# q.bk of all heads from one product of xt1 with w_wq times bk, prepared by GpSimd

## The chip, the cores and the metric

The kernel runs on the 8 cores of one Trainium2 chip. Cores 2b and 2b + 1 work on batch b, each on 128 of its 256 rows of x, and no core waits for another. The time is the device time of the slowest core in microseconds (us). Of the kernel before there are three timed runs and one profiled execution.

## The reference

A decoder layer on x of shape (4, 256, 128): self-attention, cross-attention to a context of 1601 rows per batch, and a gated feed-forward. Both attentions have 16 heads of 64. All is in 32-bit floats.

```python
x = x + _L0_attn_ref(_layernorm(x, axis=-1), P_q, P_k, P_v, P_o)
x = x + _L0_xattn_ref(_layernorm(x, axis=-1), ctx, ctx, Wq, bq, Wk, bk, Wv, bv, Wo, bo, ln_gamma, ln_beta)
x = x + _L0_ffn_ref(_layernorm(x, axis=-1), w_gate, w_up, w_down)
...
# in _L0_xattn_ref
q = (query @ Wq + bq).reshape(b, sq, N_HEAD, KEY_DIM)
k = (key @ Wk + bk).reshape(b, key.shape[1], N_HEAD, KEY_DIM)
v = (value @ Wv + bv).reshape(b, value.shape[1], N_HEAD, VALUE_DIM)
scores = jnp.einsum('bqhd,bkhd->bhqk', q, k) / TEMP
attn = jax.nn.softmax(scores, axis=-1)
```

bq and bk are drawn with spreads of 0.293 and 0.8, so they can't be left out.

## The kernel before

The program is written out by hand, one block of instructions per engine, with semaphores between the engines; the order in the code is the order in which each engine works. SP only issues loads, in the order of its block, and all of them run through one queue on the 16 DMA engines.

**Self-attention (to about 30 us).** `self_q` and `self_k` project x to queries and keys, `logits(g)` computes the logits of four heads, DVE takes maxima (`maxima_self`), ScalarE the exps (`exps_self`), and GpSimd multiplies queries and keys for the diagonal (`qk_prod`, L311). `turn_self` and `project_self` end with the sum x1 in `ps_s`. Then x1 is normalised: DVE computes mean and variance, GpSimd the inverse root `rstd` (`inverse_root(2)`, L282), DVE `xn1` (L986), and TensorE transposes it (L597) to `xt1`.

**Cross-attention (30 to 143 us).** The scores of head h are q_h . (K_h + bk_h). The kernel folds w_wk into the queries: `fold_queries` computes qf = w_wk q for groups of heads, and `scores(u, c)` multiplies it with the raw context (`ctx_hi`, `ctx_lo`, an upper and a lower part in a 32-bit format that TensorE reads faster; `split_context` on GpSimd computes the lower part). For the first pair of heads the product `w_qk` of w_wq and w_wk is formed beforehand: for that TensorE transposes the first block of w_wq (L452) and ScalarE copies it to `wq_turned`. The part of the scores that comes from bk, q_h . bk_h, is one number for a query and a head. It belongs in the bias of the exp: `bk_share` computes it on TensorE from `q_c` (the queries of a pair of heads, turned, bq added) and `bk_heads` (bk, one head to a column), for heads 0 to 7 in the first stage and 8 to 15 two heads later. DVE's `copy_share` stores it as `t_bk` and `t_bk8`. Sixteen heads are then worked off in a loop: scores of head u + 1, transposition of the exps of head u (`turn`), product with the context rows (`weigh`).

Sides of the work: the biases (`bias_got`), `fold_values` (product of w_wv and w_wo), `bv_wo` (bias of the values, on GpSimd), `round_keys` on ScalarE and the lower part of the keys on GpSimd, and the scaling of the three feed-forward weights from integers (`gate_w`, `up_w`, `down_w`, last on GpSimd).

The few lines around the change on GpSimd, all in its block:

```python
            pool.wait_ge(bias_got, 48)
            ...
            pool.tensor_copy(bk_heads[DK:P, :, 1], bk_c[DK:P, :]).then_inc(bk_done, 1)
            pool.wait_ge(bk_done, 1)

            split_context(0)
            inverse_root(2)
            split_context(1)
```

## Time and profile before

| what | value |
|---|---|
| median of the 3 timed runs (lowest, highest) | 154.86 us (154.67, 154.88) |
| profiled execution, its own time | 156.34 us |
| its slowest core, span | core 3, 154.7 us |
| spans of all cores | 151.2 to 154.7 us |
| mean granted TensorE clock, core 3 | 0.989 |
| TensorE matmuls busy, core 3 | 144.7 us (94% of the span) |
| DVE, ScalarE, GpSimd busy, core 3 | 105.1, 94.4, 23.5 us |
| loads | 6.96 MB, nearly all in the first 35 us |

The span is the time from a core's first to its last instruction; the execution's own time has 1.64 us around it. In the rows below "PE" is TensorE, "ACT" ScalarE, "POOL" GpSimd, "SPq" the queue that SP's loads are issued on. Brackets at the end of a timeline's row give how long the engine sat idle before the instruction and what it waited for.

### The profile page before, as it was taken

How to read it: one execution, taken by the hardware profiler on the slowest of the kernel's cores; microseconds unless marked ns; L12 is line 12 of the kernel's file. 1: busy time of each engine (PE TensorE's matmuls, PEld its weight loads, DVE VectorE, ACT ScalarE, POOL GpSimd, SP SyncE). 2: the span in 40 equal slices, each digit the busy share in tenths (PEclk: the TensorE clock that was granted, in tenths of full speed). 3: DMA queues.
4: the chain of work that ended last, by engine and by line, in shares of the span. 5: the costliest groups of instructions: out<-in, count | busy, mean ns of one | idle time of the engine just before them, and what ended most of it. 6: DMA issues, size and time to landing. Idle time of an engine off the chain costs nothing.

```text
span 154.7 us, 3656 instructions; the slowest of 8 cores (151.2 to 154.7 us)
## 1 busy us (share of the span) xinstructions
PE 144.7 (94%) x1058; PEld 128.0 (83%) x1058; DVE 105.1 (68%) x303; ACT 94.4 (61%) x269; POOL 23.5 (15%) x37
## 2 busy tenths in 40 slices
PE   6795997999989999999999999999999999999883
PEld 6673683989868899989989989999999998999452
DVE  1333396537888698896976878778778697544632
ACT  0132478478967865848568587495685866845050
POOL 2503050579884000000000000000000000000000
PEclk9999699999999999999999999999999999999999
DMA  3599998450000000000000000000000000000000
GB/s 102 81 325 304 262 313 195 45 170 0 0 0 2 4 0 0 4 2 0 0 6 0 0 0 4 0 0 6 2 0 0 0 4 0 0 4 2 0 0 17
DMA packets 7136, 7.18 MB, mean 46 GB/s; under 512 B 781, under 2 KB 5966, under 8 KB 7118
## 3 DMA queue, kind: packets, MB, share of 16 engines
q1 hardware_dynamic: 7118, 6.96, 16.4%
q8 instruction: 9, 0.15, 0.4%
q14 instruction: 9, 0.07, 0.1%
HBM read 6.89 MB, written 0.07 MB: 45 GB/s over the span
## 4 chain that ended last, share of the span: by engine, by line
PE 81%; DMA 7%; DVE 4%; issue 3%; SPq 2%; ACT 2%; DVEq 0%; ACTq 0%
PE ps_zy L563 21%; PE ps_t L553 15%; PE ps_s L540 9%; PE ps_s L544 7%; PE ps_s L541 7%; DMA w_wq<-in_wq 7%; PE ps_s L380 3%; PE ps_s L563 3%; PE ps_s L410 2%; PE ps_zy L588 2%; SPq L237 2%; PE ps_zy L520 1%; DVE w_vo L917 1%; PE ps_s L479 1%; ACT w_vo L739 1%
## 5 line engine op out<-in xcount | busy, mean ns | idle before, releaser
L809 ACT ACTIVATE pt_hi<-ps_t 128x512 fp32r<-128x512 f32 x64 | 32.5, 516 | 29.7 <-PE ps_t L553 29.3
L1023 DVE TENSOR_REDUCE mx<-ps_s 128x1 f32<-128x288 f32 (+1 forms) x64 | 35.3, 570 | 14.0 <-PE ps_s L544 13.9
L1051 DVE TENSOR_TENSOR pt_lo<-ps_t,pt_hi 128x512 fp32r<-128x512 f32 x64 | 36.2, 581 | 4.0 <-ACT pt_hi L809 3.8
L798 ACT ACTIVATE probs<-ps_s,ebias 128x512 f32<-128x512 f32 (+1 forms) x64 | 37.5, 595 | 0.5 <-DVE ebias L1042 0.4
L553 PE MATMUL ps_t<-ident,probs 128*128 128x128 f32 (+1 forms) x208 | 32.5, 273 | 0.8 <-DVE pt_lo L1051 0.7
L553 PEld LDWEIGHTS ps_t<-ident,probs 128*128 128x128 f32 (+1 forms) x208 | 25.0, 140 | 4.2 <-issue 2.0
L563 PE MATMUL ps_zy<-pt_hi,keys_hi 128*128 128x256 f32 (+1 forms) x91 | 26.9, 296 | 0.0
L563 PE MATMUL ps_zy<-pt_hi,keys_lo 128*128 128x256 f32 (+1 forms) x91 | 25.7, 283 | 0.0
L563 PE MATMUL ps_zy<-pt_lo,keys_hi 128*128 128x256 f32 (+1 forms) x91 | 25.7, 282 | 0.0
L540 PE MATMUL ps_s<-ctx_hi,qf_hi 128*128 128x288 f32 (+1 forms) x64 | 25.4, 397 | 0.2 <-ACT probs L798 0.2
L544 PE MATMUL ps_s<-ctx_hi,qf_lo 128*128 128x288 f32 (+1 forms) x64 | 22.1, 345 | 0.0
L541 PE MATMUL ps_s<-ctx_lo,qf_hi 128*128 128x288 f32 (+1 forms) x64 | 22.0, 344 | 0.0
L563 PEld LDWEIGHTS ps_zy<-pt_lo,keys_hi 128*128 128x128 f32 (+1 forms) x91 | 17.3, 190 | 0.6
L563 PEld LDWEIGHTS ps_zy<-pt_hi,keys_hi 128*128 128x128 f32 (+1 forms) x91 | 17.1, 188 | 0.6
L563 PEld LDWEIGHTS ps_zy<-pt_hi,keys_lo 128*128 128x128 f32 (+1 forms) x91 | 17.1, 188 | 0.0
L540 PEld LDWEIGHTS ps_s<-ctx_hi,qf_hi 128*128 128x128 f32 x64 | 12.1, 188 | 1.9 <-issue 0.8
L544 PEld LDWEIGHTS ps_s<-ctx_hi,qf_lo 128*128 128x128 f32 x64 | 12.0, 188 | 1.4
L798 ACT ACTIVATION_READ_ACCUMULATOR probs<-ps_s,ebias 128x1 f32 x64 | 13.1, 205 | 0.0
L541 PEld LDWEIGHTS ps_s<-ctx_lo,qf_hi 128*128 128x128 f32 x64 | 12.2, 190 | 0.1
L739 ACT ACTIVATE w_vo<-w_vo,nmx 128x256 f32<-128x256 f32 x16 | 7.9, 495 | 2.9 <-DVE nmx L917 2.9
L907 DVE COPY probs<-ps_s 128x512 f32<-128x512 f32 x4 | 2.8, 692 | 7.1 <-PE ps_s L410 7.1
L386 PE MATMUL ps_t<-fill 128*128 128x128 bf16 x55 | 5.0, 269 | 1.5 <-DVE fill L896 1.5
(174 smaller groups left out, 193.6 us busy)
## 6 DMA issues: line engine op xcount, KB each, us to landing
ctx_raw<-in_ctx_t SPq DMA_DIRECT2D x1, 800.5 KB, 11.0
keys_raw<-in_ctx_k SPq DMA_DIRECT2D x1, 768.0 KB
w_pq<-in_pq SPq DMA_DIRECT2D x2, 256.0 KB, 5.1
w_pk<-in_pk SPq DMA_DIRECT2D x2, 256.0 KB, 7.0
w_pv<-in_pv SPq DMA_DIRECT2D x1, 512.0 KB, 8.8
w_wq<-in_wq SPq DMA_DIRECT2D x1, 512.0 KB, 10.1
w_po<-in_po SPq DMA_DIRECT2D x1, 512.0 KB, 12.2
w_wk<-in_wk_t SPq DMA_DIRECT2D x1, 512.0 KB, 7.8
```

Source lines behind the costliest of these rows:

```text
L380: pe.matmul(bank, ident_b[:, :], blank[:, :], start=True, stop=True)
L386: pe.matmul(ps_t[1][:, 0:P], fill[:, :], fill[:, :], start=True, stop=True)
L540: pe.matmul(dst, qf_hi[:, u, :], ctx_hi[:, keys], start=True, stop=False)
L541: pe.matmul(dst, qf_hi[:, u, :], ctx_lo[:, keys], start=False, stop=False)
L544: pe.matmul(dst, qf_lo[:, u, :], ctx_hi[:, keys], start=False, stop=True).then_inc(s_mm, 1)
L553: mm = pe.transpose(ps_t[g % 2][0:n, (i % 4) * P:(i % 4 + 1) * P], probs[:, u % 2, i * P:i * P + n], ident[:, :])
L563: return pe.matmul(z, c[0:n, i, :], pt[0:n, j % 2, i, :, :].rearrange("p a n -> p (a n)"), start=first, stop=last)
L739: act.activation(turned_sign, turned_sign, ACT.Exp, bias=nmx[:, i:i + 1], scale=-1.0, accum_out=sums_s[:, i:i + 1]).then_inc(es_done, 1)
L798: act.activation(probs[:, u % 2, CUTS[c]:CUTS[c + 1]], ps_s[:, c, 0:w], ACT.Exp, bias=ebias[:, u:u + 1], scale=TEMP, accum_out=sums[:, u, ...
L809: act.activation(hi, src, ACT.Copy).then_inc(pthi_done, 1)
L1023: return dve.tensor_reduce(mx[:, u, c:c + 1], ps_s[:, c, 0:chunk_width(c)], AX.X, ALU.max)
L1051: dve.tensor_tensor(lo, src, hi.bitcast(F32), ALU.subtract).then_inc(ptlo_done, 1)
```

## The change

- **Product with bk.** SP loads bk once more, as one row of 1024 repeated for all partitions, right behind w_wq (`bk_all`, 512 KB, kept in the room of the feed-forward weights, which are one tile `ffn_w` now). GpSimd multiplies it with w_wq and adds the 64 columns of each head in six halving steps. TensorE then has q . bk of all 16 heads from one matmul of `xt1` with these 16 columns, and a second adds the share of bq . bk (`b_prod`, summed over partitions by `ones`). `copy_share` is called once, for all heads, and no longer at head 8.
- **Order.** The transposition of w_wq's block stands behind `logits(1)` on TensorE, its copy behind eight exps on ScalarE, and the exp of the diagonal one exp earlier. `round_keys(0)` stands behind the second `copy_vo`. `ones` is set earlier. The scaling of the feed-forward weights waits for `bk_share`.

```diff
+        b_prod, bq_heads = sb("b_prod", [P, 2, NP]), sb("bq_heads", [P, 2])
...
+        ffn_w = sb("ffn_w", [P, 2 * HID + HT * D])
+        gate_w, up_w = ffn_w[:, 0:HID], ffn_w[:, HID:2 * HID]
+        down_w = ffn_w[:, 2 * HID:].rearrange("p (c d) -> p c d", d=D)
+        bk_all = ffn_w[:, 0:HV].rearrange("p (a r c) -> p a r c", a=2, c=NP)
...
             load(wq_got, w_wq[:, :], wq)
+            load(bkall_got, ffn_w[:, 0:HV], bk_t.rearrange("r c -> (r c)").partition_broadcast(P))
             load(ctx_got, ctx_raw[:, 0:SK], ctx_t)
...
-            then(pool.tensor_copy(bk_heads[0:DK, :, 0], bk_c[0:DK, :]))
-            pool.tensor_copy(bk_heads[DK:P, :, 1], bk_c[DK:P, :]).then_inc(bk_done, 1)
+            then(pool.tensor_tensor(b_prod[0:DK, 0, :], bk_c[0:DK, :], bq_c[0:DK, :], ALU.mult))
+            pool.tensor_tensor(b_prod[DK:P, 1, :], bk_c[DK:P, :], bq_c[DK:P, :], ALU.mult).then_inc(bk_done, 1)
             pool.wait_ge(bk_done, 1)
+
+            pool.wait_ge(wq_got, 16)
+            pool.wait_ge(bkall_got, 16)
+            then(pool.tensor_tensor(bk_all, bk_all, w_wq[:, :].rearrange("p (c a r) -> p a r c", a=2, r=DK), ALU.mult))
+            rest = DK // 2
+            while rest:
+                ins = pool.tensor_tensor(bk_all[:, :, 0:rest, :], bk_all[:, :, 0:rest, :], bk_all[:, :, rest:2 * rest, :],
+                                         ALU.add)
+                rest //= 2
+                if rest:
+                    then(ins)
+            ins.then_inc(wqbk_done, 1)
+            pool.wait_ge(wqbk_done, 1)
 
             split_context(0)
             inverse_root(2)
             split_context(1)
...
+            pool.wait_ge(t_mm, 1)
             pool.wait_ge(ffn_got, 48)
...
             logits(0)
-            pe.wait_ge(wq_got, 16)
-            pe.transpose(ps_t[0][:, 0:P], w_wq[:, 0:P], ident[:, :]).then_inc(wqt_mm, 1)
             self_k(2)
             self_k(3)
             logits(1)
+            pe.wait_ge(wq_got, 16)
+            pe.transpose(ps_t[0][:, 0:P], w_wq[:, 0:P], ident[:, :]).then_inc(wqt_mm, 1)
...
+            def bk_share(bank):
+
+                pe.wait_ge(wqbk_done, 1)
+                pe.matmul(bank[:, 0:H], xt1[:, :], bk_all[:, :, 0, :], start=True, stop=False)
+                pe.matmul(bank[:, 0:H], ones[:, :], b_prod[:, :, :].rearrange("p a c -> p (a c)"), start=False,
+                          stop=True).then_inc(t_mm, 1)
...
             pe.wait_ge(qflo_done, 1)
-            bk_share(0, 4, ps_t[0][:, :])
+            bk_share(ps_t[0][:, :])
...
                     if u == 1:
-                        pe.wait_ge(qflo_done, 5)
-                        bk_share(4, NP, ps_z)
-                    if u == 1:
+                        pe.wait_ge(qflo_done, 4)
                         fold_queries(5)
...
+            exps_self(0, 8)
             act.wait_ge(wqt_mm, 1)
             act.activation(wq_turned[:, :], ps_t[0][:, 0:P], ACT.Copy).then_inc(wqt_cp, 1)
-            exps_self(0, 14)
+            exps_self(8, 13)
             act.wait_ge(gap_done, 1)
             act.activation(e_diag[:, :], gap[:, :], ACT.Exp).then_inc(ediag_done, 1)
-            exps_self(14, H)
+            exps_self(13, H)
```

GpSimd's instructions from the biases on, before the change; `bq_heads` and `bk_heads` are the biases by head, L318 is `split_context` and `rstd` the inverse root for xn1:

```order
L325 COPY bq_heads<-bq_c 64x1 x2
L326 COPY bk_heads<-bk_c 64x8
L327 COPY bk_heads<-bk_c 64x8
L318 TENSOR_TENSOR ctx_lo<-ctx_raw,ctx_hi 128x578
L282 TENSOR_TENSOR rstd<-var,nhalf 128x1
L318 TENSOR_TENSOR ctx_lo<-ctx_raw,ctx_hi 128x1024
```

And the same stretch of the changed kernel, where `ffn_w` holds the row of bk, then its product with w_wq, then the sums:

```order
L330 COPY bq_heads<-bq_c 64x1 x2
L331 TENSOR_TENSOR b_prod<-bk_c,bq_c 64x8
L332 TENSOR_TENSOR b_prod<-bk_c,bq_c 64x8
L337 TENSOR_TENSOR ffn_w<-ffn_w,w_wq 128x1024
L340 TENSOR_TENSOR ffn_w<-ffn_w 128x2x256
L340 TENSOR_TENSOR ffn_w<-ffn_w 128x2x128
L340 TENSOR_TENSOR ffn_w<-ffn_w 128x2x64
L340 TENSOR_TENSOR ffn_w<-ffn_w 128x2x32
L340 TENSOR_TENSOR ffn_w<-ffn_w 128x2x16
L340 TENSOR_TENSOR ffn_w<-ffn_w 128x2x8
L323 TENSOR_TENSOR ctx_lo<-ctx_raw,ctx_hi 128x578
L286 TENSOR_TENSOR rstd<-var,nhalf 128x1
```

Seven operations of GpSimd have come between the biases and the first part of the context, and so ahead of `rstd`.

TensorE's instructions from the first half of the self-attention keys (L410) on, before the change; L423 are the logits:

```order
L410 MATMUL ps_s<-xt,w_pk 128x256 x4
L402 MATMUL ps_t<-xt,w_pq 128x128 x4
L423 MATMUL ps_zy<-probs,qs 128x256 x4
L452 MATMUL ps_t<-ident,w_wq 128x128
L410 MATMUL ps_s<-xt,w_pk 128x256 x4
L423 MATMUL ps_s<-probs,qs 128x256 x8
```

And the same stretch of the changed kernel, where the keys are L428 and the logits L441:

```order
L428 MATMUL ps_s<-xt,w_pk 128x256 x4
L420 MATMUL ps_t<-xt,w_pq 128x128 x4
L441 MATMUL ps_zy<-probs,qs 128x256 x4
L428 MATMUL ps_s<-xt,w_pk 128x256 x4
L441 MATMUL ps_s<-probs,qs 128x256 x4
L473 MATMUL ps_t<-ident,w_wq 128x128
L441 MATMUL ps_s<-probs,qs 128x256 x4
```

The transposition of w_wq's block, which waits for the load of w_wq, has moved behind the second half of the keys and the logits of heads 4 to 7.

## Rows read from the trace of the kernel before

**Rows 1.** Spans and granted TensorE clock by core.
```profile
core 0: 153.1 us, clock 0.998
...
core 3: 154.7 us, clock 0.989
core 4: 152.7 us, clock 1.000
```

**Rows 2.** Timeline of TensorE on core 3: start, us, instruction, idle before.
```profile
14.62 0.30 PE L452 MATMUL ps_t<-ident,w_wq 128*128 128x128 f32 x1 [1.80 <-DMA w_wq<-in_wq]
14.76 3.64 PE L410 MATMUL ps_s<-xt,w_pk 128*128 128x256 f32 x8
...
30.22 1.16 PE L367 MATMUL ps_s<-w_wo,w_wv 64*128 64x128 f32 x16
...
31.80 0.30 PE L597 MATMUL ps_t<-ident,xn 128*128 128x128 f32 x1
```

**Rows 3.** Stretches of core 3: us, TensorE busy, granted clock, DMA share, GB/s.
```profile
15.00:18.40 3.40, 3.40 (x10) 0.53 0.98 282
26.00:30.00 4.00, 3.65 (x29) 1.00 0.53 57
```

**Rows 4.** Timeline of TensorE on core 0.
```profile
14.75 0.30 PE L452 MATMUL ps_t<-ident,w_wq 128*128 128x128 f32 x1 [1.32 <-DMA w_wq<-in_wq]
...
30.23 0.30 PE L597 MATMUL ps_t<-ident,xn 128*128 128x128 f32 x1
```

**Rows 5.** Timeline of GpSimd on core 3.
```profile
20.81 0.49 POOL L325 COPY bq_heads<-bq_c 64x1 f32<-64x1 f32 x2 [0.20 <-DMA bv_c<-in_bv_t]
...
21.75 0.19 POOL L327 COPY bk_heads<-bk_c 64x8 f32<-64x8 f32 x1
28.05 1.72 POOL L318 TENSOR_TENSOR ctx_lo<-ctx_raw,ctx_hi 128x578 fp32r<-128x578 f32 x1 [6.10 <-DVE ctx_hi L926]
30.65 0.55 POOL L282 TENSOR_TENSOR rstd<-var,nhalf 128x1 f32<-128x1 f32 x1 [0.88 <-DVE var L879]
31.75 2.36 POOL L318 TENSOR_TENSOR ctx_lo<-ctx_raw,ctx_hi 128x1024 fp32r<-128x1024 f32 x1 [0.55 <-POOL rstd L282]
...
34.64 1.90 POOL L336 TENSOR_TENSOR bv_wo<-w_wo,bv_c 128x1024 f32<-128x1024 f32 x1 [0.21 <-POOL ones L334]
36.68 2.74 POOL L340 TENSOR_TENSOR bv_wo<-bv_wo 128x512 f32<-128x512 f32 x3
```

**Rows 6.** Durations of L340 on core 3, ns: shortest, median, longest.
```profile
L340 POOL TENSOR_TENSOR bv_wo<-bv_wo x3: 457/727/1266, 36.7 to 39.0; 128x512 f32<-128x512 f32 x1, 128x256 f32<-128x256 f32 x1, 128x128 f32<-128x128 f32 x1
```

**Rows 7.** Loads of core 3: size, us from issue to landing.
```profile
w_wv<-in_wv_t SPq DMA_DIRECT2D x1, 512.0 KB, 10.8
...
gamma_all<-in_gamma SPq DMA_DIRECT2D x1, 64.0 KB, 8.2
```

**Rows 8.** Timeline of GpSimd on core 0.
```profile
19.62 0.49 POOL L325 COPY bq_heads<-bq_c 64x1 f32<-64x1 f32 x2 [0.56 <-DMA bv_c<-in_bv_t]
...
29.09 0.55 POOL L282 TENSOR_TENSOR rstd<-var,nhalf 128x1 f32<-128x1 f32 x1 [0.88 <-DVE var L879]
```

**Rows 9.** Issues of SP on core 3: start, us.
```profile
15.31 2.54 SPq L237 DMA_DIRECT2D w_wv<-in_wv_t  x1
```

**Rows 10.** Timeline of TensorE on core 3 around the two bk_share (L527).
```profile
36.31 0.95 PE L527 MATMUL ps_t<-bk_heads,q_c 128*128 128x2 f32 x8
...
39.53 0.48 PE L540 MATMUL ps_s<-ctx_hi,qf_hi 128*128 128x512 f32 x1
...
49.60 0.95 PE L527 MATMUL ps_zy<-bk_heads,q_c 128*128 128x2 f32 x8
...
51.77 0.47 PE L540 MATMUL ps_s<-ctx_hi,qf_hi 128*128 128x512 f32 x1
```

**Rows 11.** Timeline of ScalarE on core 3: ends of two exps.
```profile
39.18 0.20 ACT L798 ACTIVATION_READ_ACCUMULATOR probs<-ps_s,ebias 128x1 f32 x1
...
51.44 0.19 ACT L798 ACTIVATION_READ_ACCUMULATOR probs<-ps_s,ebias 128x1 f32 x1
```

More of the change, by code:

```diff
@@ L79, in decoder_layer @@
         head_win = sb("head_win", [P, P + H])
-        bk_heads, bq_heads = sb("bk_heads", [P, NP, 2]), sb("bq_heads", [P, 2])
+        b_prod, bq_heads = sb("b_prod", [P, 2, NP]), sb("bq_heads", [P, 2])
         wq_turned, w_qk, kq_bias = sb("wq_turned", [P, P]), sb("w_qk", [P, 2, P]), sb("kq_bias", [P, 2])
@@ L85, in decoder_layer @@
         w_vo = sb("w_vo", [P, H, D])
-        gate_w, up_w = sb("gate_w", [P, HID]), sb("up_w", [P, HID])
-        down_w = sb("down_w", [P, HT, D])
+        ffn_w = sb("ffn_w", [P, 2 * HID + HT * D])
+        gate_w, up_w = ffn_w[:, 0:HID], ffn_w[:, HID:2 * HID]
+        down_w = ffn_w[:, 2 * HID:].rearrange("p (c d) -> p c d", d=D)
+        bk_all = ffn_w[:, 0:HV].rearrange("p (a r c) -> p a r c", a=2, c=NP)
         ctx_hi, ctx_lo = sb("ctx_hi", [P, SKP], F32R), sb("ctx_lo", [P, SKP], F32R)
@@ L139, in decoder_layer @@
         blank_done = sem("blank_done")
+        bkall_got, wqbk_done = sem("bkall_got"), sem("wqbk_done")
         ones_done, pad_done, bk_done, bv_done = sem("ones_done"), sem("pad_done"), sem("bk_done"), sem("bv_done")
@@ L300, in _ @@
             pool.wait_ge(ones_done, 1)
-            then(pool.memset(bk_heads[:, :, :], 0.0))
+            then(pool.memset(b_prod[:, :, :], 0.0))
+            then(pool.memset(ones[:, :], 1.0))
             then(pool.memset(bq_heads[:, :], 0.0))
@@ L332, in _ @@
             split_context(1)
-            then(pool.memset(ones[:, :], 1.0))
             pool.wait_ge(wo_got, 16)
@@ L522, in fold_queries @@
                 mm.then_inc(qf_mm, 1)
-            def bk_share(first, last, bank):
-                for p in range(first, last):
-                    mm = pe.matmul(bank[:, 2 * (p - first):2 * (p - first) + 2], q_c[:, p, :], bk_heads[:, p, :],
-                                   start=True, stop=True)
-                mm.then_inc(t_mm, 1)
+            def bk_share(bank):
[3 more added lines that the diff above has]
+                          stop=True).then_inc(t_mm, 1)
             def scores(u, c):
@@ L571, in weigh @@
                         pe.wait_ge(qflo_done, 5)
-                        pe.wait_ge(t_done, 2)
                         pe.wait_ge(keys_split, len(KEY_PARTS))
@@ L760, in _ @@
             copy_vo(0, 4, 1)
-            act.wait_ge(keys_got, 32)
-            round_keys(0)
             def cross_bias(p, src):
@@ L787, in _ @@
             copy_vo(4, NP, 1)
+            act.wait_ge(keys_got, 32)
+            round_keys(0)
             round_keys(1)
@@ L1011, in query_rest, with copy_share @@
                     dve.tensor_tensor(lo, src, hi.bitcast(F32), ALU.subtract).then_inc(qflo_done, 1)
-            def copy_share(k, first, last, bank):
-                dve.wait_ge(t_mm, k + 1)
-                heads = slice(2 * first, 2 * last)
-                share = bank[:, 0:2 * (last - first)]
-                dve.tensor_copy(t_bk[:, heads], share)
-                dve.tensor_scalar(t_bk8[:, heads], share, TEMP, None, ALU.mult).then_inc(t_done, 1)
+            def copy_share(share):
+                dve.wait_ge(t_mm, 1)
+                by_head = share.rearrange("p (a c) -> p c a", a=2)
+                dve.tensor_copy(t_bk[:, :].rearrange("p (c a) -> p c a", a=2), by_head)
+                dve.tensor_scalar(t_bk8[:, :].rearrange("p (c a) -> p c a", a=2), by_head, TEMP, None,
+                                  ALU.mult).then_inc(t_done, 1)
             def maximum(u, c):
@@ L1032, in exp_bias @@
                 dve.wait_ge(dve_step, third)
-                if u == 8:
-                    dve.wait_ge(t_done, 2)
                 three = mark(first_maxima(u))
                 if u == 0:
-                    copy_share(0, 0, 4, ps_t[0][:, :])
+                    copy_share(ps_t[0][:, 0:H])
                     dve.wait_ge(t_done, 1)
@@ L1099, in _ @@
                     query_rest(4)
-                if u == 1:
-                    copy_share(1, 4, NP, ps_z)
                 if u == 2:
```

## The prediction

> **What bounds the kernel now.** I read the list of cores first. The time is that of the slowest core, and the cores differ: 153.1, 154.7 and 152.7 us on cores 0, 3 and 4 [rows 1]. Then TensorE's timeline in the first 32 us, where the change acts. On core 3 TensorE stands still for 1.80 us until w_wq has landed, with only one transposition of it wanted and the second half of the self-attention keys queued behind [rows 2]. The clock then falls to the lower of its two levels, 1.2 GHz: the stretch from 15.0 to 18.4 us was granted 0.53 [rows 3], so 3.4 x (1 - 0.53) = 1.6 us are lost there. Core 0 waits 1.32 us and keeps its clock [rows 4]. Behind this, TensorE's rows follow without idle time up to the transposition of xn1 (L597), at 31.80 us on core 3 and 30.23 us on core 0 [rows 2, 4]. From L597 to the end core 3 takes 154.7 - 31.8 = 122.9 us and core 0 153.1 - 30.2 = 122.9 us: whatever moves L597 moves the end by as much. So the question is when xn1 is ready, and xn1 needs `rstd`, which GpSimd computes after split_context(0) [rows 5].
>
> The profiled execution took 156.34 us, 1.64 more than its span, and 1.48 more than the median of 154.86. Its slowest core is the one that lost 1.6 us of clock; core 0's span plus 1.64 is 154.7, so the timed runs look like core 0. I keep both.
>
> **Part 1: the transposition of w_wq goes behind logits(1).** It removes the wait (1.80 us and 1.6 us of clock on core 3, 1.32 us on core 0), since self_k(2), self_k(3) and logits(1) now stand ahead of it. ScalarE's copy of it stands after eight exps instead of ahead of the first. It still comes ahead of values(0), and the last four heads wait for the sixteenth exp as before, so I give it nothing. By itself this part would let core 3 reach L597 at 31.80 - 1.80 - 1.6 = 28.4 us and core 0 at 28.9 us.
>
> **Part 2: the product with bk.** GpSimd now does, between the loads of the biases and split_context(0):
> - two copies and two products of 64x8. The four operations there now run from 20.81 to 21.94 us [rows 5]; the two products read one operand more, so 1.3 us with the semaphore behind them.
> - the product of 1024 elements per partition. The nearest rows are L318 with 2.36 us (two full operands) and L336 with 1.90 us (one operand repeated) [rows 5]. I take 2.36, and 0.15 for the semaphore: the three additions of L340 take 2.74 us, of which 1.27 + 0.73 + 0.46 = 2.45 are their own [rows 5, 6], so 0.15 lies behind each.
> - six additions of 512, 256, 128, 64, 32 and 16. The first three are 2.45 us [rows 6]; on the same line (2.1 ns an element and 0.19 us) the others are 0.32, 0.25 and 0.22. With five times 0.15 and 0.2 for the last semaphore: 4.2 us.
>
> Product and additions together are 6.7 us. Bounds: 6.2 with the product at 1.90; for the stride of 128 elements in w_wq, which no row has, 7.9 with it at one and a half times 2.36. The Trainium skill (GPSIMD Engine Reference, "Performance pitfalls for Q7 kernels") says that a read with a step over 8 bytes costs about 2.9 cycles an element instead of 1.9. By that, as an estimate, the product is some 0.85 us longer and the block 7.5 us. That speaks against the change, and no row here can show it.
>
> **Part 3: the load.** bk as a row for all partitions is 512 KB in SP's queue, behind w_wq and ahead of the context, po, the biases, w_wk, w_wo, w_wv and the keys. The queue is full there: the DMA engines were busy 0.98 of the time at 282 GB/s [rows 3]. 524,288 bytes at that rate are 1.86 us, by which everything behind lands later. Lower bound: 1.1 us, if the repeated row is read a little faster than weights. Upper bound: the three row loads of this kind (bo, gamma, beta, 64 KB each, queued behind w_wv and the keys [rows 7]) fall mostly in 26 to 30 us, where only 57 GB/s were moved [rows 3]; 512 KB at that rate are 9.2 us. Counted in rows of the destination instead (128 each, like w_wq), they would cost about 1.2 us apiece there. I take 1.86, the row of a load with 4 KB to a partition.
>
> What is late by it: GpSimd waits for the biases already now (0.20 us idle until bv_c on core 3, 0.56 on core 0 [rows 5, 8]), so its block starts 1.86 us later. w_wv lands at 15.31 + 10.8 = 26.1 us [rows 7, 9] and then at 28.0; fold_values, at 30.22 now and at 26.8 without the stall [rows 2], would wait 1.2 us, inside the longer wait for xn1 that follows. If that cover were gone, this 1.2 us would be on the path.
>
> **The sum up to L597, core 3.** 20.81 + 1.86 + 1.3 + 6.7 = 30.7 us: split_context(0) starts, now at 28.05. It takes 1.72 and 0.2 behind it: `rstd` starts at 32.6 us instead of 30.65 [rows 5], 1.9 us later, in spite of the 3.4 us that part 1 gave. Core 0: 19.62 + 1.86 + 1.3 + 6.7 + 1.92 = 31.4 us instead of 29.09 [rows 8], 2.3 us later. GpSimd used to idle 6.10 us ahead of split_context(0) and then wait 0.88 us for DVE [rows 5]; the block and the later load fill both and more.
>
> TensorE meanwhile has nothing to do from about 29.5 us (fold_values(4, 6) done) to L597 at 33.7 us on core 3. That is over 4 us, and 1.80 us sufficed on core 3 for the lower clock. I count one such fall again, 1.6 us, since the same kind of small matmuls follows.
>
> **Part 4: what TensorE saves.** Each of the two bk_share took 0.95 us [rows 10]; one is left with half the matmuls, 0.5 us. That is 1.4 us less work, but nearly nothing on the path. Behind the first, TensorE starts scores(1, 0) at 39.53 us, and this waits for ScalarE's exp of the same bank, ended at 39.18 + 0.20 = 39.38 us [rows 10, 11]; that exp goes back through the bias to DVE's maxima, not to this work. Behind the second, scores(3, 0) at 51.77 us waits for an exp that ended at 51.44 + 0.19 = 51.63 us in the same way. So each can give 0.1 us at most. The rounding of the first keys, moved behind the copies of w_vo, takes up idle time of ScalarE ahead of round_queries(2), and may cost that 0.1 again. I take -0.1 us for all; if the exps were no cover, it would be -1.4 us.
>
> **Sum.** Core 3: 154.7 + 1.9 + 1.6 - 0.1 = 158.1 us, plus 1.64 = 159.7, against 156.34 of that execution. Core 0: 153.1 + 2.3 + 1.6 - 0.1 = 156.9, plus 1.64 = 158.5, against 154.86. The slowest core is now the one whose biases land last, between these two. I say **159.0 us**, 2.7% slower than the median.
>
> **The rivals.**
> - No fall of the clock. Core 0's 1.32 us of idle did not cause one, and much longer waits are all that changed. Then 159.0 - 1.6 = 157.4 us. For it: a wait in two pieces (w_wv, then xn1) may hold the clock up.
> - The other side, faster: GpSimd's block fits. Core 3 then gains the stall. It decides at load plus block: `rstd` at 30.65 needs 30.65 - 20.81 - 1.3 - 1.92 = 6.6 us, against my 8.5; to gain all of the stall it takes 3.2 us. Against it: even my low bounds give 1.1 + 6.2 = 7.3. If it did fit, core 4, which has no stall and 152.7 us, would set the time: 152.7 - 0.1 + 1.64 = 154.2 us.
> - No change: a block and load around 6 us, slowest core near where it was, 154.9 us.
> - The repeated row is read slowly. At 57 GB/s the load takes 9.2 us, 7.3 more than I count, and biases, w_wk and all are later by it: 166 us; half-way, 162 us. For it: the low rate while the three row loads run. Against it: a row of 4 KB spreads the reads over eight times the addresses. The Trainium skill (DMA: Bandwidth & Descriptors, "Latency and other measured facts") reports that streams whose rows lie a large power of two apart drop to half their rate, and guesses at memory channels met in lock-step; all partitions reading one row are in lock-step too. By half the rate the load would be 3.7 us and the time 160.9 us, an estimate; whether it holds here no row shows.
>
> **How the numbers follow.** Forecast, 0.62. No fall of the clock, 0.16. Slow row, 0.11. Fits, 0.06. No change, 0.05. The range reaches from 156.1 (no fall, low bounds of load and block: 157.4 - 0.8 - 0.5) to 162.5 us (half-way slow row). It leaves out the faster case, no change and the slowest rows, 0.2 together. A measurement of this kernel tells about 0.2% from no change. Faster by more than that: 0.06, within it: 0.05, slower: 0.89.
>
> **What would show it.** GpSimd: no idle time between the biases and split_context(0); the product near 2.4 us, the six additions near 4.2 with their waits; `rstd` at 31 to 33 us on every core, and its wait on DVE gone. TensorE: no wait for w_wq, idle for 2 to 5 us ahead of the transposition of xn1, put down to DVE, and the granted clock near 0.5 behind it. L597 to the end still 122.9 us, or 1.6 more with the fall. SP: w_wk and w_wv some 1.9 us later. The prediction is wrong if GpSimd's small operations cost much less than their line of rows, or the biases land before 19 us on every core.

## The result, and the profile after

| | kernel before | changed kernel |
|---|---|---|
| median of five runs | 154.88 us (154.67 to 155.22) | 164.14 us (162.93 to 165.14) |
| ratio to before, 95% interval | | 1.060 [1.057, 1.063] |
| profiled execution | 156.34 us | 165.14 us |

The change costs 9.3 us. 159.0 us was forecast, with 156.1 to 162.5 as its range: the sign was right and the size was not. (Ratios, here and below, leave out the executions in which one die ran at a lower clock, or that took over 1.5% more than the fastest of the same kernel; the medians of the experiments have them in.)

I read the cores first. They were within 3.5 us of one another before, and are 8 us apart now [rows 1]:

```profile
core 0: 161.3 us, clock 0.977
...
core 3: 161.4 us, clock 0.979
...
core 6: 163.5 us, clock 0.967
core 7: 155.5 us, clock 0.989
```

Core 6 sets the time. Its GpSimd timeline (start, us, instruction, idle before and what ended it) is the place where the change acts, and answers to [rows 5, 8]:

```profile
16.31 1.28 POOL L316 TENSOR_TENSOR probs<-qs,probs 128x512 f32<-128x512 f32 x1 [2.70 <-DVE probs L923]
24.76 0.83 POOL L330 COPY bq_heads<-bq_c 64x1 f32<-64x1 f32 x2 [7.17 <-DMA bv_c<-in_bv_t]
...
26.55 2.86 POOL L337 TENSOR_TENSOR ffn_w<-ffn_w,w_wq 128x1024 f32<-128x1024 f32 x1 [0.27 <-POOL b_prod L332]
29.90 3.96 POOL L340 TENSOR_TENSOR ffn_w<-ffn_w 128x512 f32<-128x512 f32 x6 [0.50 <-POOL ffn_w L337]
34.06 1.40 POOL L323 TENSOR_TENSOR ctx_lo<-ctx_raw,ctx_hi 128x578 fp32r<-128x578 f32 x1 [0.20 <-POOL ffn_w L340]
35.67 0.55 POOL L286 TENSOR_TENSOR rstd<-var,nhalf 128x1 f32<-128x1 f32 x1 [0.20 <-POOL ctx_lo L323]
36.42 2.34 POOL L323 TENSOR_TENSOR ctx_lo<-ctx_raw,ctx_hi 128x1024 fp32r<-128x1024 f32 x1 [0.20 <-POOL rstd L286]
```

Three things are to be seen. GpSimd stands still for 7.17 us until the last of the three biases has landed, at 24.8 us, while the latest core before had them at 20.8 [rows 5]. Then biases, product, additions and the first half of ctx_lo follow one another, with no gap over 0.50 us, until `rstd` at 35.67 us. And the second half of ctx_lo, the last row, now starts 0.20 us behind `rstd`; in the kernel before 0.55 us lay between them [rows 5].

That last gap matters for VectorE, which computes xn1 in it. First the row of xn1 on core 3 of the kernel before, then core 6 of the changed kernel:

```profile
31.30 0.35 DVE L986 TENSOR_SCALAR xn<-x,mv,rstd 128x128 f32<-128x128 f32 x1 [0.60 <-POOL rstd L282]
```

```profile
36.33 2.52 DVE L1002 TENSOR_SCALAR xn<-x,mv,rstd 128x128 f32<-128x128 f32 x1 [8.20 <-POOL rstd L286]
```

The same instruction takes 2.52 us instead of 0.35, on all eight cores. It ends at 38.85 us, 0.09 us behind the 2.34 us of ctx_lo on GpSimd. So the two do not run beside each other: xn1 waits until GpSimd is through. The Trainium skill (SBUF — State Buffer, "SBUF: two separate sides") says that a VectorE instruction in one of its two-port modes, or with two inputs in SBUF, shares one pair of ports with GpSimd, that whichever of the two starts first holds the pair for its whole instruction, and that the other blocks fully. The trace agrees with that length of block, to a tenth of a microsecond. Who starts first does not follow from the recorded starts here: the row of xn1 begins 0.09 us ahead of GpSimd's, and it is xn1 that waits.

TensorE of core 6, against [rows 2]:

```profile
16.27 0.33 PE L473 MATMUL ps_t<-ident,w_wq 128*128 128x128 f32 x1
...
28.66 1.16 PE L385 MATMUL ps_s<-w_wo,w_wv 64*128 64x128 f32 x16 [0.94 <-DMA w_wv<-in_wv_t]
...
38.99 0.45 PE L614 MATMUL ps_t<-ident,xn 128*128 128x128 f32 x1 [8.72 <-DVE xn L1002]
```

The wait for w_wq is gone, as it is on every core. In its place there is one of 8.72 us for xn1 (2.1 to 8.7 us by core), and behind it the granted clock is at the lower level, 1.2 GHz. The stretches of core 6 (us; busy time of each engine; granted clock, DMA share, GB/s):

```profile
32.00:36.00 4.00, 0.00 (x0) 0.00 (x0) 0.00 (x0) 0.00 (x0) 3.02 (x7) 0.65 0.52 162
36.00:39.00 3.00, 0.01 (x1) 0.04 (x1) 2.52 (x1) 0.00 (x0) 2.59 (x3) 0.50 0.00 0
39.00:42.00 3.00, 3.00 (x16) 2.55 (x17) 0.40 (x2) 0.53 (x2) 2.86 (x2) 0.50 0.02 5
42.00:50.00 8.00, 7.78 (x52) 6.98 (x52) 5.57 (x15) 6.54 (x18) 4.67 (x5) 0.91 0.00 0
```

The core takes 163.5 - 39.0 = 124.5 us from the transposition of xn1 (now L614) to its end. The eight cores in a table, each number from a row like those above ("rest" is the span less the start of L614, "clock" the granted clock of the 6 us behind it):

| core | biases | `rstd` | L614 | idle before | clock | rest | biases before |
|---|---|---|---|---|---|---|---|
| 0 | 22.70 | 33.51 | 36.83 | 7.03 | 0.64 | 124.5 | 19.62 |
| 1 | 19.84 | 30.71 | 34.03 | 2.24 | 0.72 | 124.0 | 19.10 |
| 2 | 20.22 | 31.14 | 34.46 | 2.15 | 1.00 | 122.5 | 17.72 |
| 3 | 21.76 | 32.88 | 36.20 | 5.42 | 0.50 | 125.2 | 20.81 |
| 4 | 20.93 | 32.06 | 35.38 | 5.42 | 0.69 | 124.2 | 18.76 |
| 5 | 21.77 | 32.70 | 36.02 | 2.14 | 1.00 | 122.6 | 18.68 |
| 6 | 24.76 | 35.67 | 38.99 | 8.72 | 0.63 | 124.5 | 19.20 |
| 7 | 18.53 | 29.54 | 32.86 | 2.14 | 1.00 | 122.6 | 18.75 |

From the biases to `rstd` it is 10.8 to 11.1 us on every core, and from there 3.3 us to L614. The rest is 122.5 or 122.6 where the clock held and 124.0 to 125.2 where it fell. So the spread of the cores is that of the biases and of the clock. The last row of this section is the one bk_share that is left, on core 1 (L545, L546):

```profile
40.12 0.29 PE L545 MATMUL ps_t<-ffn_w,xt 128*128 128x16 f32 x2
40.26 0.37 PE L546 MATMUL ps_t<-b_prod,ones 128*128 128x16 f32 x2
```

### The profile page after: what moved, and what is told of

It is laid out like the page before. It is cut to its first block, busy times and chain, and to the rows that moved or that the text cites. A ratio compares the mean times of both kernels' runs of the same rounds, so it can differ in the third digit from the quotient of the medians.

```text
span 163.5 us, 3646 instructions; the slowest of 8 cores (155.5 to 163.5 us)
## 1 busy us (share of the span) xinstructions
PE 144.2 (88%) x1046; PEld 127.7 (78%) x1046; DVE 107.3 (66%) x301; ACT 94.3 (58%) x269; POOL 29.7 (18%) x44
## 4 chain that ended last, share of the span: by engine, by line
PE 66%; SPq 9%; POOL 6%; DMA 5%; issue 4%; DVE 4%; ACT 3%; POOLq 0%; DVEq 0%; ACTq 0%
PE ps_zy L581 20%; PE ps_t L571 13%; SPq L240 9%; PE ps_s L558 8%; PE ps_s L562 6%; PE ps_s L559 6%; DMA bv_c<-in_bv_t 5%; PE ps_s L398 3%; PE ps_s L581 3%; POOL ffn_w L340 2%; PE ps_zy L605 2%; POOL ffn_w L337 2%; DVE xn L1002 2%; DVE pt_lo L1065 1%; PE ps_s L529 1%
## 5 line engine op out<-in xcount | busy, mean ns | idle before, releaser
L825 ACT ACTIVATE pt_hi<-ps_t 128x512 fp32r<-128x512 f32 x64 | 32.5, 516 | 29.5 <-PE ps_t L571 29.1
L558 PE MATMUL ps_s<-ctx_hi,qf_hi 128*128 128x288 f32 (+1 forms) x64 | 25.5, 399 | 0.5 <-ACT probs L814 0.4
L581 PEld LDWEIGHTS ps_zy<-pt_lo,keys_hi 128*128 128x128 f32 (+1 forms) x91 | 17.3, 190 | 0.6
L614 PE MATMUL ps_t<-ident,xn 128*128 128x128 f32 x1 | 0.4, 447 | 8.7 <-DVE xn L1002 8.7
L1002 DVE TENSOR_SCALAR xn<-x,mv,rstd 128x128 f32<-128x128 f32 x1 | 2.5, 2516 | 8.2 <-POOL rstd L286 8.2
## 6 DMA issues: line engine op xcount, KB each, us to landing
ffn_w<-in_bk_t SPq DMA_DIRECT2D x1, 512.0 KB, 10.6
```

Source lines behind the costliest of these rows:

```text
L558: pe.matmul(dst, qf_hi[:, u, :], ctx_hi[:, keys], start=True, stop=False)
L581: return pe.matmul(z, c[0:n, i, :], pt[0:n, j % 2, i, :, :].rearrange("p a n -> p (a n)"), start=first, stop=last)
L825: act.activation(hi, src, ACT.Copy).then_inc(pthi_done, 1)
L1002: dve.tensor_scalar(xn1[:, :], x1[:, :], mv[:, 0, 0:1], rstd[:, 0:1], ALU.subtract, ALU.mult).then_inc(xn_done, 1)
```

## The experiments

The theory after the result had four parts: xn1 blocked by ctx_lo (2.2 us), biases that land later than by the bytes of the load, a block that is some 1 us longer than counted, and the fall of the clock. Each run below takes one away or makes it alone.

### 1. GpSimd waits for xn1

The changed kernel with one wait more:

```
             inverse_root(2)
+            pool.wait_ge(xn_done, 1)
             split_context(1)
```

> The changed kernel, and GpSimd waits for xn1 before the second split_context. Theory P (shared way into SBUF): xn1 took 2.52 us instead of 0.35 because GpSimd's split_context of 1024 elements ran at the same time; with the wait it takes 0.35 again, its transposition starts 2.2 us earlier on every core, and the time falls from 164.1 to 161.9 us. Theory Q (xn1 is slow for another reason, such as loads still landing or DVE's long idle time): xn1 stays at 2.5 us and the time at 164.1 us, or 0.3 more.

Measured: 162.2 us (161.55 to 164.3), ratio to before 1.045 [1.037, 1.052], against 1.060. The slowest core, 4, with GpSimd, VectorE and TensorE:

```profile
34.55 0.55 POOL L286 TENSOR_TENSOR rstd<-var,nhalf 128x1 f32<-128x1 f32 x1 [0.20 <-POOL ctx_lo L323]
35.76 2.35 POOL L323 TENSOR_TENSOR ctx_lo<-ctx_raw,ctx_hi 128x1024 fp32r<-128x1024 f32 x1 [0.66 <-DVE xn L1003]
```

```profile
35.21 0.34 DVE L1003 TENSOR_SCALAR xn<-x,mv,rstd 128x128 f32<-128x128 f32 x1 [7.50 <-POOL rstd L286]
```

```profile
35.70 0.45 PE L615 MATMUL ps_t<-ident,xn 128*128 128x128 f32 x1 [6.87 <-DVE xn L1003]
```

xn1 is back at 0.34 or 0.35 us on all cores, and L615 follows `rstd` by 1.15 us instead of 3.3 (1.40 on core 0). That is 2.2 us on nearly every core, and the ratio fell by 1.5% of 155 us, 2.3 us. What is left is still 7 us.

### 2. Three instructions more in GpSimd's idle time, in the kernel before

```
+            for n in range(3):
+                then(pool.memset(idle_room[:, n:n + 1], 0.0))
             pool.memset(ctx_raw[:, SK:SKP], 0.0).then_inc(pad_done, 1)
```

> The kernel before, with three memsets of one element added to GpSimd's stream where it idles at 8 us. Theory S: the 0.55 us gap of GpSimd between rstd and the second split_context in the kernel before is a hiccup at a fixed place of its instruction stream (0.50 us stands at the same count of instructions in the changed kernel, behind L337), and it let xn1 through first. Three more instructions move it away: the split then starts 0.20 us behind rstd, xn1 takes 2.5 us, and the time is 154.9 + 2.2 = 157.1 us, or 1.6 more with a fall of the clock. Theory T: xn1 is let through first for another reason: nothing changes, 154.9 us.

Measured: ratio 1.017 [1.008, 1.026], from two executions only (157.67, the profiled one, and 157.74 us), so the size is rough. GpSimd, VectorE and TensorE of core 0:

```profile
28.38 0.55 POOL L283 TENSOR_TENSOR rstd<-var,nhalf 128x1 f32<-128x1 f32 x1 [0.88 <-DVE var L882]
29.14 2.35 POOL L321 TENSOR_TENSOR ctx_lo<-ctx_raw,ctx_hi 128x1024 fp32r<-128x1024 f32 x1 [0.20 <-POOL rstd L283]
```

```profile
29.04 2.53 DVE L989 TENSOR_SCALAR xn<-x,mv,rstd 128x128 f32<-128x128 f32 x1 [0.60 <-POOL rstd L283]
```

```profile
31.71 0.30 PE L600 MATMUL ps_t<-ident,xn 128*128 128x128 f32 x1 [2.15 <-DVE xn L989]
```

Three tiny memsets at 8 us, when GpSimd has nothing to do, make the kernel some 1.7% slower: the gap behind `rstd` shrinks from 0.55 to 0.20 us on all cores, and xn1 is blocked on all of them. So the kernel before owed its 0.35 us to a gap in GpSimd's stream that stands at a place in the stream and not at a time. TensorE's wait of 2.15 us brought the lower clock on five of the eight cores (rest 124.3 us) and not on the other three (122.6 to 122.8).

### 3. The load alone, in the kernel before

```
             load(wq_got, w_wq[:, :], wq)
+            load(bkall_got, ffn_w[:, 0:HV], bk_t.rearrange("r c -> (r c)").partition_broadcast(P))
```

Nothing reads the row; the feed-forward weights later take its place in the tile.

> The kernel before with the load of the row of bk (512 KB) behind w_wq, and nothing that uses it. Theory: the loads behind land 1 to 2.5 us later; the biases stay covered by GpSimd's idle time, w_wv makes TensorE wait up to 2 us on the cores without a stall, which are not the slowest: 154.9 to 156.5 us. Rival (slow row): biases and w_wv land 5 us later or more, 158 us and above.

Measured: 156.76 us (154.83 to 171.14, 11 runs), ratio 1.005 [1.000, 1.009]; the profiled execution took 157.28 us. The row of the biases, then that of w_wv's first reader and that of the transposition of xn1 (L601), all on core 3 (compare [rows 5] and [rows 2]):

```profile
22.84 0.49 POOL L328 COPY bq_heads<-bq_c 64x1 f32<-64x1 f32 x2 [4.92 <-DMA bv_c<-in_bv_t]
```

```profile
29.05 1.26 PE L371 MATMUL ps_s<-w_wo,w_wv 64*128 64x128 f32 x16 [1.45 <-DMA w_wv<-in_wv_t]
...
31.10 0.48 PE L601 MATMUL ps_t<-ident,xn 128*128 128x128 f32 x1
```

The biases land at 19.9 to 23.3 us and on GpSimd it matters little: behind its small copies it still waits 1.39 us for VectorE's ctx_hi on core 3. On TensorE it matters on some cores. `fold_values` stands ahead of L601 and waits for w_wv, so that L601 starts 3.15 us behind `rstd` on core 3 and 4.28 on core 0, for 1.15 on the other six; core 0 is the slowest of this profile, with 155.6 us. So the load has two ways to the end: the late w_wv, up to 3 us on two of eight cores here, which the prediction named as what would be on the path if the wait for xn1 were no cover, and the late biases, once a block on GpSimd stands behind them.

### 4. The block ahead of the wait for the biases

The changed kernel; product and additions need only w_wq and the row of bk, so they move up:

```
+            pool.wait_ge(wq_got, 16)
+            pool.wait_ge(bkall_got, 16)
+            then(pool.tensor_tensor(bk_all, bk_all, w_wq[:, :].rearrange(...), ALU.mult))
+            ...                      # the six additions
             pool.wait_ge(bias_got, 48)
```

> The changed kernel with GpSimd's product and six additions ahead of its wait for the biases, not behind. Theory: the 8 us block runs from 17.7 to 25.6 us, where it waited for the biases; rstd at 28.5 us, xn1 still 2.5 us long, its transposition at 31.9 us on nearly all cores: 156.5 us, or 158.0 with the fall of the clock. Rival: other late loads (w_po, w_wv) hold the cores and the block's place matters little: 161 us or more.

Measured: 158.8 us (158.24 to 159.13), ratio 1.024 [1.017, 1.030]. Core 0, GpSimd and TensorE:

```profile
17.83 2.89 POOL L329 TENSOR_TENSOR ffn_w<-ffn_w,w_wq 128x1024 f32<-128x1024 f32 x1 [0.27 <-POOL probs L316]
...
28.47 0.55 POOL L286 TENSOR_TENSOR rstd<-var,nhalf 128x1 f32<-128x1 f32 x1 [0.20 <-POOL ctx_lo L323]
```

```profile
31.79 0.30 PE L614 MATMUL ps_t<-ident,xn 128*128 128x128 f32 x1 [2.65 <-DVE xn L1002]
```

The same work, started at 17.8 us on this core (19.5 on the last one) instead of behind biases that land at 18.5 to 24.8, puts `rstd` between 27.8 and 30.1 us, and 3.6% of the time is back. Six of the eight cores still lose their clock (rest 123.9 to 124.1 us, for 122.4 on the other two); 158.0 us was expected with such a fall. It was the place behind the biases that was dear, more than the block's length.

### 5. Part 1 of the change alone

The kernel before, with only the later transposition of w_wq, its copy behind eight exps, the exp of the diagonal one exp earlier and the later rounding of the first keys. TensorE's part of the edit:

```
-            pe.wait_ge(wq_got, 16)
-            pe.transpose(ps_t[0][:, 0:P], w_wq[:, 0:P], ident[:, :]).then_inc(wqt_mm, 1)
             self_k(2)
             self_k(3)
             logits(1)
+            pe.wait_ge(wq_got, 16)
+            pe.transpose(ps_t[0][:, 0:P], w_wq[:, 0:P], ident[:, :]).then_inc(wqt_mm, 1)
```

> The kernel before with part 1 of the change alone: transposition of w_wq behind logits(1), its copy behind eight exps, the first keys rounded behind the second copy of w_vo. No load, no block on GpSimd. If part 1 does what the prediction gave it (the wait of 1.3 to 1.8 us for w_wq goes and all behind it moves up until the transposition of xn1, at 28.5 to 29 us instead of 30.2 to 31.8), the time is 153.3 to 153.6 us. Rival: another wait takes its place (w_wv, which lands at 26 us, or rstd), and the time stays at 154.9. Second rival: the later copy of w_wq or the later keys cost something on ScalarE, 155.3 or more.

Measured: 153.29 us (153.01 to 154.35, 11 runs) against 154.42 of the kernel before in the same set, ratio 0.995 [0.993, 0.997]. Core 3, GpSimd and TensorE:

```profile
27.42 0.55 POOL L282 TENSOR_TENSOR rstd<-var,nhalf 128x1 f32<-128x1 f32 x1 [0.82 <-DVE var L880]
```

```profile
28.56 0.30 PE L597 MATMUL ps_t<-ident,xn 128*128 128x128 f32 x1
```

L597 starts at 28.1 to 28.7 us on all cores; 28.4 and 28.9 were forecast for cores 3 and 0. This part does what it was said to do, and this is the fastest kernel of the study.

### 6. Part 1 and the wait for xn1

The edit of run 5, and in GpSimd's part of the same kernel the wait for xn1 of run 1.

> As the kernel with part 1 alone, and GpSimd waits for xn1 before it begins the second half of ctx_lo. In the kernel before this wait should cost nothing and give nothing, since a gap of 0.55 us in GpSimd's stream let xn1 through by luck (xn1 takes 0.35 us there). With part 1 alone the gap's place in the stream is unchanged, so the same time as without the wait, 153.3 to 153.6 us. Rival: the gap hangs on time and not on the place in the stream; then part 1 alone shows an xn1 of 2.5 us and some 155.6 us, and this kernel is 2.2 us faster than it.

Measured: 154.3 us (153.16 to 170.59, 12 runs), ratio 0.998 [0.995, 1.000], spans of 151.0 to 151.5 us in the profiled execution as in run 5 (151.0 to 151.4). The median is 0.7 us above what was expected, but the executions of both kernels fall into a group near 153.3 us and one near 154.4, and the intervals overlap; xn1 takes 0.34 or 0.35 us in both. In run 5, without the wait, the gap behind `rstd` is still 0.54 us, though `rstd` stands 3.2 us earlier than before on core 3 and 2.1 us on core 0: it belongs to the place in the stream. The wait gives nothing here, and whether it costs some tenths of a microsecond is open; but with it the kernel does not hang on a gap.

### 7. TensorE kept busy ahead of xn1

The kernel of run 1, and on TensorE:

```
+            fillers(60)
             pe.wait_ge(xn_done, 1)
             pe.transpose(ps_t[0][:, 0:P], xn1[:, :], ident[:, :]).then_inc(xt_mm, 1)
```

> The changed kernel with GpSimd waiting for xn1, as in the first experiment, and 60 small bf16 products of no use on TensorE ahead of its wait for xn1 (some 4 us at 2.4 GHz), so that it does not stand still for 5 to 6 us there. If the fall of the granted clock behind the wait costs 1.6 us on the slowest core, the time is 160.6 us against 162.2, and the stretch behind the transposition is granted over 0.9. Rival: the time of the slowest core is set by the late biases alone and the products only delay xn1's transposition: 162.2 us or some tenths more.

Measured: 161.06 us (159.81 to 162.2), ratio 1.043 [1.038, 1.048]; by the ratio this is run 1 again (1.045). The sizes that each theory expected are not told apart by the time. The cores tell more. TensorE's rows on core 6, and the stretch behind them (us, busy time of each engine, granted clock), then the same of core 0:

```profile
29.14 3.52 PE L405 MATMUL ps_t<-fill 128*128 128x128 bf16 x60
34.47 0.30 PE L616 MATMUL ps_t<-ident,xn 128*128 128x128 f32 x1 [1.80 <-DVE xn L1004]
```

```profile
35.00:39.00 4.00, 4.00 (x33) 3.60 (x30) 2.07 (x6) 2.52 (x8) 3.77 (x2) 1.00 0.01 2
```

```profile
28.38 3.52 PE L405 MATMUL ps_t<-fill 128*128 128x128 bf16 x60
35.29 0.44 PE L616 MATMUL ps_t<-ident,xn 128*128 128x128 f32 x1 [3.39 <-DVE xn L1004]
```

```profile
35.00:39.00 4.00, 3.71 (x19) 3.30 (x20) 1.14 (x4) 0.73 (x2) 3.45 (x2) 0.50 0.00 0
```

On six cores the clock behind L616 was 2.4 GHz (five without idle time, core 6 with 1.80 us), and their rest is 122.4 to 122.6 us. On cores 0 and 4, whose xn1 came 3.39 and 2.78 us behind the last product of no use, it fell, and their rest is 125.2. So the fall goes with the idle time, and costs up to 2.7 us; but it was the late cores, which set the time, that the products did not reach. Nor are the products free: on cores 1, 2, 3 and 7 TensorE was still at them when xn1 was ready, and L616 stands 3.2 to 4.3 us behind `rstd` instead of 1.15.

### 8. Shorter bk_share in the kernel before

```
-                for p in range(first, last):
-                    mm = pe.matmul(bank[:, 2 * (p - first):2 * (p - first) + 2], q_c[:, p, :], bk_heads[:, p, :],
-                                   start=True, stop=True)
+                mm = pe.matmul(bank[:, 0:2 * (last - first)], q_c[:, first, :],
+                               bk_heads[:, first:last, :].rearrange("p c a -> p (c a)"), start=True, stop=True)
```

> The kernel before with each bk_share cut from four matmuls to one of eight columns (the shares of heads 2 and up of each four are computed from the wrong queries, so the output is another). TensorE does some 1.4 us less in all at the two places. If exps of ScalarE cover both places, as the prediction has it, the time falls by 0.1 to 0.2 us at most: 154.7 to 154.9. Rival: the two places are on the path, and it falls by 1.4 us, to 153.5.

Measured: 153.98 us against 154.42 in the same set, ratio 0.997 [0.995, 0.998], so 0.5 us less. The rest is 122.2 to 122.5 us on all cores, against 122.8 to 123.0 before. The place on core 3:

```profile
32.78 0.29 PE L526 MATMUL ps_t<-bk_heads,q_c 128*128 128x8 f32 x2
```

It takes 0.29 us at each place, for 0.95 [rows 10]. Of the 1.3 us that TensorE saves, 0.4 to 0.5 reach the end; 0.1 to 0.2 were expected. The exps cover two thirds of it, not all.

### 9. The changed kernel without the load

The load of the row is left out, and the product reads w_wq twice. The block keeps its size.

```
-            load(bkall_got, ffn_w[:, 0:HV], bk_t.rearrange("r c -> (r c)").partition_broadcast(P))
...
-            then(pool.tensor_tensor(bk_all, bk_all, w_wq[:, :].rearrange("p (c a r) -> p a r c", a=2, r=DK), ALU.mult))
+            then(pool.tensor_tensor(bk_all, w_wq[:, :].rearrange("p (a r c) -> p a r c", a=2, c=NP), w_wq[:, :].rearrange("p (c a r) -> p a r c", a=2, r=DK), ALU.mult))
```

> The changed kernel without the load of bk as a row; the product reads w_wq twice in its place (the same sizes and the same stride; the share of bk in the output is another). GpSimd's block stays whole. Theory A, the load costs more than its 1.86 us because it makes the biases land late and unevenly: without it they land as before (17.6 to 20.8 us), the block ends at 31.7 us at the latest, the transposition of xn1 stands near 20.8 + 10.9 + 0.65 + 2.5 + 0.15 = 35.0 us on the slowest core instead of 39.0, and the time falls by 3 to 4 us, to some 160.5 us. Theory B, the load is worth its bytes alone: 1.9 us less, 162.2 us. Theory C, the biases are late in the changed kernel for another reason, such as GpSimd or the order of the program: 164 us as before.

Measured: 159.44 us, ratio 1.028 [1.021, 1.034]. The slowest core of the profile, 1:

```profile
19.88 0.49 POOL L329 COPY bq_heads<-bq_c 64x1 f32<-64x1 f32 x2 [2.74 <-DMA bv_c<-in_bv_t]
...
30.42 0.55 POOL L285 TENSOR_TENSOR rstd<-var,nhalf 128x1 f32<-128x1 f32 x1 [0.30 <-DVE var L893]
```

```profile
33.74 0.30 PE L612 MATMUL ps_t<-ident,xn 128*128 128x128 f32 x1 [2.14 <-DVE xn L1000]
```

The biases land at 17.3 to 19.9 us, as before. 1.060 / 1.028 is 3.1%, 4.8 us: in this place the load is worth more than twice its 1.86 us of bytes, and more than the 3 to 4 us that I expected. Between the slowest cores of the two profiles (core 6 of the changed kernel, core 1 here) 5.7 us lie, and 4.9 of them are in when the biases land.

### 10. The same bytes from different rows

```
-            load(bkall_got, ffn_w[:, 0:HV], bk_t.rearrange("r c -> (r c)").partition_broadcast(P))
+            load(bkall_got, ffn_w[:, 0:HV], wq)
```

> The changed kernel with the same 512 KB into the same tile, but read from the 128 different rows of wq instead of 128 times from one row of bk (the share of bk in the output is another). If the repeated row is what makes the biases late, they land at 19 to 22 us and the time falls to 161 to 162 us. If it is the bytes and packets in front of the biases alone, they land as in the changed kernel, 18.5 to 24.7 us with a mean near 21.2, and the time is 164 us again.

Measured: 163.0 us (162.4 to 163.67), ratio 1.054 [1.048, 1.060], overlapping the 1.060 [1.057, 1.063] of the changed kernel. The biases land at 19.0 to 23.4 us, with a mean of 20.8; the slowest core, 5:

```profile
23.43 0.49 POOL L330 COPY bq_heads<-bq_c 64x1 f32<-64x1 f32 x2 [4.22 <-DMA bv_c<-in_bv_t]
```

The three profiles with the repeated row in the same kernel (changed kernel, runs 1 and 7) have means of 21.3, 20.9 and 21.3 us and latest cores at 24.8, 23.7 and 23.0. So at most some half a microsecond of the lateness is the repeated row's, and of the time 0.6% by the ratios, which the overlap of the intervals does not tell from nothing; the rest comes with the 512 KB in front of the biases.

### 11. Runs 4 and 1 together

The block ahead of the biases, with the edit of run 4, and the wait for xn1 of run 1.

> The kernel with the block ahead of the wait for the biases, and with GpSimd waiting for xn1 ahead of the second half of ctx_lo: the two halves of the explanation together. The block before the biases gave 158.8 us; the collision on xn1 was still in it on all cores with 2.2 us. If both are separate, 156.5 us. Rival: on the cores where TensorE did not stand still long the 2.2 us were covered, and it stays at 157.5 or more. In both cases it is not faster than the kernel before, since rstd stands at 28.4 us instead of 27.2 to 27.4 as with the new order alone.

Measured: 154.77 us, ratio 0.998 [0.994, 1.001]. Core 0, GpSimd and TensorE:

```profile
28.01 0.55 POOL L286 TENSOR_TENSOR rstd<-var,nhalf 128x1 f32<-128x1 f32 x1 [0.20 <-POOL ctx_lo L323]
```

```profile
29.16 0.30 PE L615 MATMUL ps_t<-ident,xn 128*128 128x128 f32 x1 [0.48 <-DVE xn L1003]
```

More than expected: from 1.024 to 0.998 is 2.6%, 4.0 us, for a wait on xn1 that itself gives 2.2 us. The other part is the clock. TensorE stands still for 0.17 to 0.48 us instead of mostly 2.65, no core loses its clock, and the rest is 122.4 to 122.6 us on all eight. All of the change is in this kernel, in another order, and it is as fast as the kernel before. It is not faster than part 1 alone (0.995 [0.993, 0.997], run 5), so nothing shows that the single bk_share pays for the block and the load.

### 12. The block in pieces

Product and two additions ahead of the biases, the four small additions behind split_context(1), and the wait for xn1:

```
+            ...                      # the waits for w_wq and the row, the product
+            then(add(32))
+            then(add(16))
             pool.wait_ge(bias_got, 48)
...
             split_context(0)
             inverse_root(2)
+            pool.wait_ge(xn_done, 1)
             split_context(1)
+            then(add(8))
+            then(add(4))
+            then(add(2))
+            add(1).then_inc(wqbk_done, 1)
```

> A version that tries to keep all of the change and lose nothing: product and the first two additions in GpSimd's idle time ahead of the biases, the four small additions behind the second half of ctx_lo, and GpSimd waiting for xn1 ahead of that half. The product begins at 17.8 us when the row has landed, 5.9 us with its two additions, then 1.4 us for the biases: split_context(0) starts at 25.1 us, against 24.4 to 24.9 with the new order alone. The sums are then ready at 33 us, and bk_share wants them at 36 or later. The transposition of xn1 should stand at 28.7 to 29 us, w_wv (landing at 28) may hold TensorE up for another us, and the single bk_share saves 0.4 us behind it: 153.3 to 154.5 us, about the new order alone. Rival: the 1.86 us that the row takes in the queue of loads and the later w_wv bring back a wait and a fall of the clock on the slowest core: 156 us or more.

Measured: 154.2 us (153.8 to 169.46, 10 runs), ratio 0.998 [0.995, 1.001]; the profiled execution took 154.02 us. Core 3, GpSimd and TensorE:

```profile
27.81 0.55 POOL L286 TENSOR_TENSOR rstd<-var,nhalf 128x1 f32<-128x1 f32 x1 [0.81 <-DVE var L899]
```

```profile
29.04 0.33 PE L618 MATMUL ps_t<-ident,xn 128*128 128x128 f32 x1
```

L618 stands at 28.3 to 29.9 us (28.7 to 29 expected, and up to one more where w_wv is late), `rstd` again waits for VectorE and not for GpSimd, and the rest is 122.3 to 122.6 us. The time is within the range expected and not below that of part 1 alone: 0.3 to 0.4 us are gained behind L618, but the latest core reaches it 1.2 us later than the latest of run 5. On core 2 the product could only begin at 19.0 us; on core 0 TensorE waited 0.94 us for w_wv.

## Why the prediction was wrong, point by point

**Part 1 was right.** The wait for w_wq went on all cores, and alone it brings L597 to 28.1 to 28.7 us (run 5; 28.4 and 28.9 forecast).

**Where the sum failed.** The forecast for core 3 and what the slowest core showed, in the terms of the sum:

| term | forecast | core 6 | difference |
|---|---|---|---|
| biases landed | 20.81 + 1.86 = 22.7 | 24.8 | +2.1 |
| biases to `rstd` | 1.3 + 6.7 + 1.92 = 9.9 | 10.9 | +1.0 |
| `rstd` to the transposition of xn1 | 1.15 | 3.3 | +2.2 |
| transposition to the end | 122.9 + 1.6 - 0.1 = 124.4 | 124.5 | +0.1 |
| span | 158.1 | 163.5 | +5.4 |

**The failed step is the third row: that xn1 follows `rstd` as before.** The prediction read 0.55 us between `rstd` and split_context(1) and took no note of what ran in it. "L597 at 33.7" carried over the 1.15 us from `rstd` to L597 unchanged, but these held only because of the gap. Runs 1 and 2 show it from both sides: ordering GpSimd behind xn1 gives 2.3 us back, and closing the gap in the kernel before costs 1.7%. No rival had this collision. With the collision taken away (run 1) the kernel takes 162.2 us, which the range still held.

**"Its block starts 1.86 us later" was mis-sized.** By the mean of the cores the biases are late by 2.2 us (21.3 against 19.1), near the 1.86. But the time is that of the slowest core, and in the five profiles with the 512 KB in front of the biases (changed kernel, runs 1, 3, 7, 10) the latest core has them at 23.0 to 24.8 us, in the six without (kernel before, runs 2, 5, 6, 8, 9) at 19.2 to 20.8. Run 9 prices the load at 3.1%, and run 3 at 0.5% where no block waits behind the biases. The rival of the slow row had the size and the wrong cause: behind w_wq the row itself landed at 5.9 + 10.6 = 16.5 us on core 6, 1.8 us behind w_wq, and different rows gave the same time within the noise (run 10). What spreads the biases is open: over the eight cores they lie 3.2 to 6.2 us apart in the five profiles with the load and 1.0 to 3.1 in the six without. On core 6 the last of them, bv_c, was issued at 16.06 us and took 8.6 us to land; in the kernel before it was 13.5 and 5.5.

**The block was 1.0 us longer.** On core 6 the operations on the biases took 1.8 us for 1.3 (1.44 on the other cores; on core 6 VectorE's casts of ctx_hi ran beside them until 25.54 us); the product 2.86 for 2.36, with 0.50 behind it where 0.15 was counted; the six additions 3.96 for 4.0 (4.25 to 4.50 on six of the other cores); split_context(0) 1.40 for 1.72, perhaps because those casts, which ran on beside it for 0.45 us in the kernel before, were over. `rstd` was said to stand at 31 to 33 us on every core and stood at 29.5 to 35.7. Between its bounds of 1.90 and 3.5 the product lies 0.5 above the value taken. I put that down to the stride, but no run has the product without it. The Trainium skill (GPSIMD Engine Reference, "Performance pitfalls for Q7 kernels") has 2.9 cycles an element for 1.9 in such a read, which made 0.85 us in the estimate; no more than 0.5 is measured, and the measurement decides.

**The fall of the clock was right in kind.** It was forecast once, at 1.6 us. Five of eight cores fell, by 1.5 to 2.7 us; core 6 lost about 2.0 (124.5 against 122.5). "No fall" was right for three cores, and none of them was the slowest. That "1.80 us sufficed" is no rule either: core 6 of run 7 had the same 1.80 us and kept its clock.

**bk_share was mis-sized.** It gives 0.3 to 0.5 us and not 0.1 (run 8, and the rest of 122.5 or 122.6 where the clock held; 122.9 before). On core 6 this and the dearer fall cancel, so that "transposition to the end" is right by 0.1 us for no good reason.

**What did not happen.** "Fits" and "no change" were rightly held unlikely as the kernel stood, but with the block ahead of the biases and GpSimd ordered behind xn1, it is no change (run 11). The prediction looked at how long the block is and not at the last thing in front of it: GpSimd was free at 17.6 us on core 6, both operands were there from about 16.5, and it stood for 7.17 us ahead of work that could have run.

## What to carry to other kernels

Before adding work to GpSimd, look at what VectorE does in each gap that the work may close: here a VectorE instruction of 0.35 us stood still for all of GpSimd's next one, 2.3 us. Put the new work ahead of waits on which it does not depend. Where the slowest of eight cores is the time, take the latest landing and not the mean, and allow for more spread once more bytes stand in front of it. And ask of a load what else is queued behind it: w_wv was late with the biases, and mattered as soon as TensorE no longer waited for xn1.
